# Down products of expert steps 22 to 35 as three fp32r matmuls, with the queues reordered

### Which function is being tuned?

```python
x = x + _L0_xattn_ref(_layernorm(x), ctx, ctx, mask, ...)   # 8 heads, 32 batches of 64 tokens, D = 128
x = x + _L0_ffn_ref(_layernorm(x), ...)
...
def _L0_ffn_ref(hidden_states, ...):      # 2048 tokens, 16 experts and 2 shared ones, F = 128
    topk_idx, tw = _route(x, router_w, bias)
    combine = (one_hot(topk_idx, E) * tw[..., None]).sum(1)
    h = einsum('td,edf->etf', x, gate_w)
    u = einsum('td,edf->etf', x, up_w)
    y = einsum('etf,efd->etd', silu(h) * u, down_w)
    routed = einsum('etd,te->td', y, combine)
    sh = silu(x @ sh_gate_w) * (x @ sh_up_w) @ sh_down_w
    return routed + sh
```

### Which lines change?

`SPLIT_FROM` falls from 36 to 22, so 14 more down products are split; the down products, `act_high` and `act_low` are the functions of before. The lists of calls of all engines stand in another order, and so do some of SyncE's first loads. Of the lists the diff shows the loads and what surrounds steps 22 to 35.

```diff
-SPLIT_FROM = 36
+SPLIT_FROM = 22
...
@@ SyncE
+            context(2, CH, ld_c)
+            columns(2, CH, ld_xt[2])
+            rows(1, 2, ld_x1)
             swapped(0, 1, ld_swap0)
-            rows(1, 2, ld_x1)
+            rows(2, CH, ld_x)
             columns(1, 2, ld_xt[1])
-            context(2, CH, ld_c)
-            rows(2, CH, ld_x)
-            columns(2, CH, ld_xt[2])
             swapped(1, CH, ld_swap)
...
@@ GpSimd
-            dn_low(2)
+            split_lo(7)
+            weigh(21)
+            inverse_root(3, 3)
+            weigh(22)
+            weigh(23)
+            weigh(24)
             dn_low(3)
-            weigh(21)
-            weigh(22)
-            inverse_root(3, 3)
-            weigh(23)
-            split_lo(7)
-            weigh(24)
+            dn_low(4)
             weigh(25)
...
@@ ScalarE
+            normalise(3, 3)
+            act_high(22)
             gate(24)
             gate(25)
-            normalise(3, 3)
             take_xm(3)
-            split_hi(8)
+            act_high(23)
+            router_sigmoid(1)
+            act_high(24)
             gate(26)
             gate(27)
-            router_sigmoid(1)
             gate(28)
+            act_high(25)
+            act_high(26)
             gate(29)
+            act_high(27)
             gate(30)
+            act_high(28)
...
@@ DVE
             gate_up(23)
             gate_up(24)
+            act_low(22)
+            take_logits(3)
+            act_low(23)
+            act_low(24)
             gate_up(25)
-            gate_up(26)
-            take_logits(3)
-            gate_up(27)
             bias_scores(1)
             group_scores(1)
+            gate_up(26)
+            gate_up(27)
             gate_up(28)
+            act_low(25)
+            gate_up(29)
+            act_low(26)
+            act_low(27)
...
@@ TensorE
             up(23)
             up(24)
             up(25)
+            turn_xm(3)
+            down(19)
+            down(20)
+            route(3)
             up(26)
             down(21)
-            turn_xm(3)
-            up(27)
-            route(3)
             down(22)
             down(23)
+            down(24)
+            up(27)
             up(28)
             up(29)
-            down(24)
+            up(30)
             down(25)
+            up(31)
             down(26)
+            up(32)
             down(27)
```

More of the change, by code:

```diff
@@ L515, in _ @@
             pool.wait_ge(const_step, 2)
+            group_order()
             mask_context(0)
@@ L525, in _ @@
             normalise_probs(0)
-            inverse_root(0, 1)
+            mask_context(2)
             normalise_probs(1)
-            bias_row_2()
             subtract_max(2)
             subtract_max(3)
+            normalise_probs(2)
+            inverse_root(0, 1)
+            normalise_probs(3)
+            subtract_max(4)
+            subtract_max(5)
+            subtract_max(6)
             add_beta(0)
+            bias_row_2()
+            normalise_probs(4)
+            mask_context(3)
@@ L534, in _ @@
             inverse_root(0, 2)
[L535 to L543, removed]
+            subtract_max(7)
             normalise_probs(5)
-            mask_context(3)
-            subtract_max(7)
+            normalise_probs(6)
             split_lo(0)
-            normalise_probs(6)
-            normalise_probs(7)
+            split_lo(1)
             inverse_root(1, 0)
@@ L553, in _ @@
             subtract_max(8)
+            normalise_probs(7)
+            add_b2(0)
             subtract_max(9)
-            add_b2(0)
+            subtract_max(10)
             normalise_probs(8)
+            split_lo(2)
+            add_beta(1)
             normalise_probs(9)
-            subtract_max(10)
-            add_beta(1)
+            inverse_root(0, 3)
             inverse_root(2, 0)
+            subtract_max(11)
+            add_beta(2)
+            inverse_root(3, 0)
             normalise_probs(10)
-            split_lo(1)
@@ L565, in _ @@
[L565 to L570, removed]
             inverse_root(1, 1)
+            normalise_probs(11)
+            add_b2(1)
             subtract_max(12)
-            add_b2(1)
-            normalise_probs(11)
+            subtract_max(13)
             normalise_probs(12)
-            subtract_max(13)
+            normalise_probs(13)
             subtract_max(14)
-            normalise_probs(13)
@@ L583, in _ @@
             subtract_max(15)
+            inverse_root(2, 1)
             normalise_probs(14)
-            inverse_root(2, 1)
-            add_beta(2)
             normalise_probs(15)
-            add_beta(3)
             inverse_root(3, 1)
             split_lo(3)
-            inverse_root(1, 2)
             split_lo(4)
             split_lo(5)
-            split_lo(6)
+            add_beta(3)
+            inverse_root(1, 2)
+            inverse_root(1, 3)
             add_b2(2)
-            inverse_root(1, 3)
@@ L597, in _ @@
-            dn_low(0)
-            inverse_root(2, 2)
-            dn_low(1)
             weigh(4)
             weigh(5)
+            dn_low(0)
             weigh(6)
             weigh(7)
+            inverse_root(2, 2)
             weigh(8)
@@ L607, in _ @@
             weigh(11)
-            add_b2(3)
-            inverse_root(3, 2)
             weigh(12)
+            dn_low(1)
+            dn_low(2)
             weigh(13)
@@ L613, in _ @@
             weigh(15)
+            split_lo(6)
+            inverse_root(3, 2)
+            add_b2(3)
             weigh(16)
@@ L800, in _ @@
             key(0, 0)
+            key(0, 1)
             fold_high(2)
-            key(0, 1)
-            fold_high(3)
             key(0, 2)
@@ L806, in _ @@
             key(0, 4)
+            fold_high(3)
             key(0, 5)
@@ L810, in _ @@
             cT_high(1)
[L811 removed]
             key(1, 0)
[L813 removed]
             key(1, 1)
             key(1, 2)
+            exponent(0)
             key(1, 3)
[L818 removed]
             key(1, 4)
@@ L822, in _ @@
             key(1, 5)
+            fold_high(4)
             key(1, 6)
-            key(1, 7)
+            fold_high(5)
             spread(0)
             cT_high(2)
+            key(1, 7)
+            exponent(2)
             heads_out(0, 0)
+            exponent(3)
             heads_out(0, 1)
-            exponent(2)
-            exponent(3)
             spread(1)
+            heads_out(1, 0)
+            heads_out(1, 1)
             key(2, 0)
@@ L837, in _ @@
             key(2, 3)
-            heads_out(1, 0)
+            spread(2)
             split_hi(0)
-            heads_out(1, 1)
-            spread(2)
+            key(2, 4)
+            spread(3)
+            heads_out(2, 0)
             exponent(4)
             exponent(5)
+            exponent(6)
+            key(2, 5)
+            key(2, 6)
             heads_out(2, 1)
[L847 to L852, removed]
@@ L853, in _ @@
-            key(2, 6)
+            key(2, 7)
+            heads_out(3, 1)
             heads_out(3, 0)
-            heads_out(3, 1)
+            spread(4)
             exponent(7)
-            key(2, 7)
-            spread(4)
+            split_hi(1)
+            cT_high(3)
+            spread(5)
             heads_out(4, 0)
             heads_out(4, 1)
-            cT_high(3)
-            spread(5)
-            split_hi(1)
             normalise(1, 0)
+            exponent(8)
+            key(3, 0)
@@ L866, in _ @@
+            turn_x1(0)
+            split_hi(2)
+            heads_out(5, 1)
+            spread(6)
+            spread(7)
             heads_out(5, 0)
[L867 to L870, removed]
             hidden(0, 0)
-            exponent(8)
+            hidden(0, 1)
             exponent(9)
-            hidden(0, 1)
             heads_out(6, 1)
-            spread(7)
+            exponent(10)
+            spread(8)
             key(3, 1)
-            spread(8)
+            key(3, 2)
@@ L881, in _ @@
             heads_out(6, 0)
-            split_hi(2)
-            exponent(10)
-            key(3, 2)
             key(3, 3)
-            spread(9)
-            heads_out(7, 0)
             heads_out(7, 1)
             key(3, 4)
+            heads_out(7, 0)
+            spread(9)
             key(3, 5)
-            heads_out(8, 0)
+            heads_out(8, 1)
+            normalise(3, 0)
             key(3, 6)
             key(3, 7)
-            heads_out(8, 1)
-            normalise(3, 0)
+            exponent(11)
@@ L897, in _ @@
+            take_xm(0)
             spread(10)
+            heads_out(8, 0)
+            normalise(1, 1)
+            dn_high(0)
+            heads_out(9, 0)
+            turn_x1(1)
+            dn_high(1)
             heads_out(9, 1)
-            take_xm(0)
+            exponent(12)
+            hidden(1, 0)
+            mT_high(0)
             split_hi(3)
[L901 to L907, removed]
+            exponent(13)
@@ L908, in _ @@
             heads_out(10, 1)
-            turn_x1(1)
```

(382 more changed lines are left out.)

14 lines of the change are left out of this document (3 added, 11 removed).

### What does the profiler show before the change?

How to read it: one execution, slowest core, us unless ns; L and a number is a source line. 1 busy time by engine, 2 the same in 40 slices (tenths; PEclk the granted TensorE clock), 3 DMA queues, 4 the chain that set the end, 5 groups by cost and what they waited for, 6 DMA issues and landing times.

```text
span 295.2 us, 4566 instructions
## 1 busy us (share of the span) xinstructions
PE 288.6 (98%) x1458; PEld 211.3 (72%) x1458; DVE 179.9 (61%) x477; ACT 160.9 (54%) x297; POOL 183.7 (62%) x167
## 2 busy tenths in 40 slices
PE   7999999999999999999999999999999999999995
PEld 7564667756877678866766666757668888888884
DVE  0818854646865676777464347387855756566662
ACT  2555677577479566955634352744164555546451
POOL 2125777456747577262777778766606787878781
PEclk9999999999999999999999999999999999999999
DMA  5799800000030000300662323330027236324101
GB/s 188 260 263 249 286 6 1 0 2 0 3 107 0 3 1 2 107 0 10 246 244 80 142 74 120 120 118 2 0 74 278 85 142 211 108 111 143 71 2 71
DMA packets 9575, 29.01 MB, mean 98 GB/s; under 512 B 1232, under 2 KB 2256, under 8 KB 9424
## 3 DMA queue, kind: packets, MB, share of 16 engines
q1 hardware_dynamic: 8688, 27.15, 27.6%
q10 hardware_dynamic: 864, 1.57, 1.6%
HBM read 27.54 MB, written 1.18 MB: 97 GB/s over the span
## 4 chain that ended last, share of the span: by engine, by line
PE 87%; DVE 5%; issue 3%; DMA 2%; ACT 1%; POOL 1%; ACTq 0%; DVEq 0%; POOLq 0%
PE bank L1470 16%; PE bank L1471 15%; PE bank L1472 15%; PE bank L1553 10%; PE bank L1680 9%; PE bank L1541 6%; PE bank L1513 5%; PE bank L1522 3%; PE bank L1582 3%; PE bank L1575 3%; DMA w_in<-in_w_attn 2%; PE bank L1604 1%; PE bank L1595 1%; PE bank L1568 1%; PE bank L1686 1%
## 5 line engine op out<-in xcount | busy, mean ns | idle before, releaser
L507 POOL TENSOR_TENSOR k_T<-x_T,k_T 128x512 f32<-128x512 f32 x64 | 94.7, 1489 | 41.2 <-DVE x_T L1241 31.2
L772 ACT ACTIVATE x_T<-bank 128x512 f32<-128x512 f32 x72 | 42.7, 598 | 69.4 <-PE bank L1472 68.3
L1241 DVE TENSOR_TENSOR x_T<-bank,x_T 128x512 f32<-128x512 f32 x64 | 43.8, 689 | 50.6 <-ACT x_T L772 27.6
L1470 PE MATMUL bank<-mT_hi,we_hi 128*128 128x512 f32 x144 | 62.6, 435 | 0.1
L1471 PE MATMUL bank<-mT_lo,we_hi 128*128 128x512 f32 x144 | 56.9, 395 | 0.0
L1472 PE MATMUL bank<-mT_hi,we_lo 128*128 128x512 f32 x144 | 56.8, 395 | 0.0
L1680 PE MATMUL bank<-k_T,w_in 128*128 128x512 f32 x74 | 34.7, 594 | 0.0
L1470 PEld LDWEIGHTS bank<-mT_hi,we_hi 128*128 128x128 f32 x144 | 27.1, 188 | 9.7 <-issue 3.8
L1553 PEld LDWEIGHTS bank<-vo,o_T 128*128 128x128 f32 x256 | 30.2, 192 | 4.2 <-issue 3.0
L1471 PEld LDWEIGHTS bank<-mT_lo,we_hi 128*128 128x128 f32 x144 | 27.1, 188 | 8.2 <-issue 2.9
L1553 PE MATMUL bank<-vo,o_T 128*128 128x128 f32 x256 | 31.8, 278 | 0.0
(11 more groups left out here) (131 smaller groups left out, 498.4 us busy)
## 6 DMA issues: line engine op xcount, KB each, us to landing
k_T<-comb_dram SPq DMA_DIRECT2D x32, 512.0 KB, 3.7
w_in<-in_w_gu SPq DMA_DIRECT2D x3, 768.0 KB, 4.6
w_in<-in_w_dn SPq DMA_DIRECT2D x1, 1152.0 KB, 19.0
w_in<-in_w_attn ACTq DMA_DIRECT2D x4, 256.0 KB, 5.5
w_in<-in_w_attn SPq DMA_DIRECT2D x2, 512.0 KB, 8.4
ctx_swap<-in_ctx_in SPq DMA_DIRECT2D x2, 384.0 KB, 15.7
out_x<-ctx_all SPq DMA_DIRECT2D x3, 256.0 KB, 4.7
x_all<-in_x SPq DMA_DIRECT2D x2, 256.0 KB, 6.9
```

Source lines behind the costliest of these rows:

```text
L507: pool.tensor_tensor(act[n % 4], s_u[n % 2], comb[u % RING][:, c % 2 * CW:(c % 2 + 1) * CW], ALU.mult).then_inc(weighed_ready, 1)
L772: a.activation(silu[n % 2], h_bank[n % 2][:], ACT.Silu).then_inc(silu_ready, 1)
L1241: v.tensor_tensor(into, u_bank[n % 2][:], silu[n % 2], ALU.mult).then_inc(s_u_ready, 1)
L1470: pe.matmul(dst, w_hi, m_hi, start=start, stop=False)
```

### How fast was the old version?

| | before |
|---|---|
| device time, median of 3 runs | 295.8 us (295.69 to 295.83) |
| span of the profiled execution | 295.2 us |
| TensorE busy (matmul) | 288.6 us, 98% |
| DVE busy | 179.9 us, 61% |
| ScalarE busy | 160.9 us, 54% |
| GpSimd busy | 183.7 us, 62% |

### What was expected?

The prediction took TensorE to bound the kernel: 295.8 us less 2.5 us for cheaper down products makes 293.3 us, put at 293.5 us for a few tenths lost to waits in reordered queues, range 291.8 to 296.0 us.

### Faster or slower?

Slower: a run takes 1.6% more time than it did.

The changed kernel takes 300.6 us (median of 4 runs, 299.47 to 301.04), the kernel before 295.75 us beside it: ratio 1.0158, 95% interval 1.0132 to 1.0183. It is 4.9 us slower. The profiled executions have spans of 299.3 and 295.2 us. A span is some 1.7 us shorter than the device time of its execution (299.3 us for 301.04 us), so the profile before belongs to an execution of about 297 us, and the two spans lie 4.1 us apart and not 4.9 us.

What follows compares the result with a forecast made beforehand.

Steps and rivals of the forecast that it cites:

- TensorE bounds the kernel where the change acts: Between 170 and 260 us TensorE is always busy, idle 6.6 of 295.2 us overall, so saved matmul time shortens the kernel.
- A split product is 0.18 us cheaper, 2.5 us for 14: Down products of steps 22 to 35: 0.68 us as three fp32r matmuls against 0.86 us, about 2.5 us off TensorE.
- Both have that room: Steps 22 to 35, about 60 us: ScalarE and DVE can absorb 14 roundings (8.6 us) and 14 subtractions (9.5 us).
- From step 42 on the same chain: Steps 22 to 35: products ready about 1.3 us later do no harm, as from step 42 on TensorE is never idle.
- I take the new orders as neutral: Reordered engine queues: little to win, with only about 1 us idle between the ends; a few tenths lost to waits.
- The rival named: Start: swapped context behind 1.28 MB more loads; a 3 us wait gives 296.5 us; no own chance, slower overall 0.13.

### Why was the prediction wrong?

The main cause is a collision on operands, not a lack of free time on the engines. Splitting a down product, into three fp32r matmuls for one fp32 matmul, needs a rounding on ScalarE and a subtraction on DVE. The 14 added subtractions read two operands from SBUF while GpSimd, which works in SBUF too, is busy three quarters of the time (11.11 of the 15 us from 200 to 215 us). They took 1.07 us each and not 0.68 us, lengthened GpSimd's weightings (one 128x512 multiplication for each routed step) to 1.52 us in that stretch (1.30 us without the collision), and filled DVE between 200 and 215 us to 14.66 of 15 us, so that TensorE waited 3.5 us for it after 185 us. With nothing changed but the place of one of the two operands, PSUM for SBUF, they took 0.69 us each and the kernel 295.8 us and not 300.6 us: the collision costs 4.8 us.

The prediction point by point:

- TensorE bounds the kernel where the change acts. This held: what the kernel lost stands in its trace as idle time of TensorE, 12.0 us against 6.6 us before, with 4.3 us of the growth between 185 and 245 us.
- A split product is 0.18 us cheaper, 2.5 us for 14. The price was right: a split product in the changed kernel runs from 204.16 to 204.85 us, 0.69 us against 0.86 us. Of the 2.5 us about two thirds came through: with the collision away, the split in the new orders takes 295.8 us, the same orders without the split 297.4 us, so 1.6 us, and each of the two times is uncertain by some 0.6 us.
- "Both have that room", for 8.6 us more on ScalarE and 9.5 us more on DVE. This is the step that failed. ScalarE's share was right (617 ns each). DVE's 682 ns was a mean over steps 36 to 68 and was carried to a stretch with other neighbours; there the 14 took 1.07 us each, 14.7 us, and in a DVE queue that also holds the second half's routing. The price was wrong, and with it the room: at 0.69 us each, with one operand in PSUM, the 14 do fit. The sum had no term for waits on DVE.
- "From step 42 on the same chain", of rounding and subtraction in front of the down product, "already runs behind a TensorE that is never idle." True, but no evidence for steps 22 to 35. From step 42 on the collision is there too, and falls on the other engine. One step of the loop in the changed kernel, first DVE's timeline, then GpSimd's:

```profile
249.74 0.69 DVE L1255 TENSOR_TENSOR x_T<-bank,x_T 128x512 f32<-128x512 f32 x1 [0.79 <-ACT x_T L772]
250.35 0.68 DVE L1260 TENSOR_TENSOR act_lo<-k_T,act_hi 128x512 fp32r<-128x512 f32 x1
```

```profile
250.51 1.68 POOL L507 TENSOR_TENSOR k_T<-x_T,k_T 128x512 f32<-128x512 f32 x1 [0.41 <-DVE x_T L1255]
```

  The subtraction starts first and takes its 0.68 us; the weighting starts 0.16 us later and takes 1.68 us instead of about 1.28 us. GpSimd has 0.4 us of idle time in each step, so this costs nothing: TensorE is busy for 15.00 us of the 15 us from 245 us on. In steps 22 to 35 GpSimd has other pieces to do and is often at work already when the subtraction comes, and then the subtraction is the one that waits, with TensorE behind it. Rows of 1.67 us for this weighting stood in the trace before the change, in the same loop, and were the warning; the last one, with no subtraction left beside it, took 1.27 us:

```profile
285.93 1.67 POOL L507 TENSOR_TENSOR k_T<-x_T,k_T 128x512 f32<-128x512 f32 x1 [0.41 <-DVE x_T L1241]
288.01 1.27 POOL L507 TENSOR_TENSOR k_T<-x_T,k_T 128x512 f32<-128x512 f32 x1 [0.41 <-DVE x_T L1241]
```

  The Trainium skill, "SBUF — State Buffer", section "Who interferes with whom", says that a DVE instruction with two SBUF inputs contends with a GpSimd instruction that reads SBUF, and that the order of issue decides which of the two blocks. The runs agree on both orders: 1.68 us for GpSimd as the second, up to 1.78 us for the subtraction, and with one input in PSUM 0.69 us for the subtraction and 1.30 us for the weightings of that stretch.
- "I take the new orders as neutral", with a few tenths for waits. They are not: with the split taken back they alone took 297.4 us, 1.6 us more than before. In that trace TensorE waits 1.1 us for the normalised rows of the last chunk and 0.8 us for the folded weights at the start, which it did not before; in return a wait of 0.8 us before is gone. Moving the first of the two pieces later brought nothing (297.8 us), so the exact place is open. The old orders were no better for the split: with its added calls placed as in the loop from step 42 on it took 306.1 us there.
- The rival named, that the swapped copy of the context arrives late behind 1.28 MB more of loads and holds up the first attention product, did not happen: that product starts at 30.97 us, before at 32.41 us. The right rival would have been DVE.

The sum as measured: 295.8 us, + 1.6 us for the orders, - 1.6 us for the cheaper products, + 4.8 us for the collision, makes 300.6 us. The terms are differences between the measured times, in these orders, so they must add up; what each is due to is shown by the edit behind it.

### What carries over to other kernels?

Before adding an operation to an engine with free time, look at where its operands lie and what the neighbour engine does in that stretch: a DVE operation on two SBUF operands beside a busy GpSimd cost over half as much again here (1.07 us for 0.68 us), and which of the two pays was set by who started first. A mean duration from one stage is not a price in another; look at the other engine's rows for the stretched partner. When several queues are reordered together with a change, price the order by itself: here it cost 1.6 us that had been taken as nothing.

### What did the runs show of the hardware?

The stretching hit more than the added operations, and more than the change: a routing piece of 128x128 (L1198 after, L1184 before) took 1.37 us in the changed kernel and 1.38 us in the kernel before, both beside a GpSimd operation, and 0.28 us in the changed kernel with one operand of the 14 subtractions moved to PSUM, where GpSimd was idle at that moment.

Long waits of TensorE cost more than their length. In the kernel with the split in the old orders TensorE waited 1.81 and then 3.59 us, and between 200 and 210 us its granted clock was 0.67 in the mean, so that for a while it ran at the lower level, 1.2 GHz. That stretch, with the columns of the stretches above, and TensorE's timeline of that kernel:

```profile
200.00:210.00 10.00, 8.18 (x26) 6.52 (x27) 4.95 (x10) 3.44 (x7) 4.79 (x4) 0.67 0.01 2
```

```profile
201.82 0.77 PE L1498 MATMUL bank<-act_hi,key_room 128*128 128x512 f32 x1 [3.59 <-DVE act_lo L1260]
202.38 0.63 PE L1499 MATMUL bank<-act_lo,key_room 128*128 128x512 f32 x1
202.81 0.63 PE L1500 MATMUL bank<-act_hi,dn_lo 128*128 128x512 f32 x1
203.24 0.63 PE L1498 MATMUL bank<-mT_hi,we_hi 128*128 128x512 f32 x1
```

Matmuls start 0.43 us apart there, and 0.23 us apart at the full clock. In the changed kernel, with waits of at most 1.7 us, the clock stayed at its full level.
